# Two-layer transformer: f16 parts for value, output and weight-transpose products, 16-product gate sums, two load queues, and unread products among the first maximum blocks

## What was changed

- Layer 0 attention: the value weights of head pairs 1 to 7 and the output weights are cut into f16 high and low parts; value products and output products (but the last unit's) are three f16 products instead of one fp32 product. The context is cut into parts by ScalarE (high) and GpSimd (low), and the output product comes nine turns behind its sum instead of five. The feed-forward weights are cut into parts before the transposes, which then run on f16; ScalarE copies both parts at once. The `masked` output is bfloat16.
- Gate: the 64 products become 16. The DRAM rows are laid out so that the rows of four heads and 512 queries lie together, and the first unit's loads go out on two queues, SyncE's and ScalarE's. 15 unread products instead of 17 follow the gate sums.
- Layer 1 attention: three unread products instead of four stand at the start, and one of 256 columns stands behind each of the first eight maximum blocks. `identb` is made by GpSimd in the block before.

```diff
-                        due.setdefault(turn + 5, []).insert(0, ("yo", ys[-1][1]))
+                        CAST[turn + 6] = ys[-1][1]
+                        LOW[turn + 7] = ys[-1][1]
+                        due.setdefault(turn + 9, []).insert(0, ("yo", ys[-1][1]))
...
+            pool.wait_ge(s_ldw["v"], 16)
+            pool.tensor_copy(wv_part[0][:, :, :], wv[:, 2:, :]).then_inc(s_hw, 1)
+            pool.wait_ge(s_hw, 3)
+            pool.tensor_tensor(wv_part[1][:, :, :], wv[:, 2:, :], wv_part[0][:, :, :], ALU.subtract).then_inc(s_ws, 1)
...
+            def weight_split(g):
+                pool.wait_ge(s_fh, g + 1)
+                pool.tensor_tensor(raw_part[:, 1, :], weight_rows(g), raw_part[:, 0, :], ALU.subtract).then_inc(s_fl, 1)
...
+            def context_low(u):
+                pool.wait_ge(s_ch, u + 1)
+                pool.tensor_tensor(ctxn_part[:, u % 2, 1, :], ctxn[:, :], ctxn_part[:, u % 2, 0, :], ALU.subtract)\
+                    .then_inc(s_cl, 1)
...
+            def context_high(u):
+                act.wait_ge(s_cx, u + 1)
+                if u >= 2:
+                    act.wait_ge(s_yp, AT["yo", u - 2] + 1)
+                act.activation(ctxn_part[:, u % 2, 0, :], ctxn[:, :], ACT.Copy).then_inc(s_ch, 1)
...
-                    mm = pe.matmul(out[:, t * P:(t + 1) * P], xt[:, (4 * g + t) * P:(4 * g + t + 1) * P],
-                                   wv[:, 2 * p:2 * p + 2, :].rearrange("m h d -> m (h d)"), start=True, stop=True)
+                    for m, (x_at, w_at) in enumerate(((0, 0), (0, 1), (1, 0))):
+                        w = wv_part[w_at][:, 2 * p - 2:2 * p, :].rearrange("m h d -> m (h d)")
+                        mm = pe.matmul(out[:, tokens], x_part[:, g, x_at, tokens], w, start=m == 0, stop=m == 2)
...
-                    for t in range(4):
-                        last = pe.transpose(ps_y[:, t * P:(t + 1) * P], raw[name][:, t, 0:P] if o is None
-                                            else raw[name][:, o, t * P:(t + 1) * P], ident[:, :])
+                    for part in range(2):
+                        for t in range(4):
+                            last = pe.transpose(turned[:, part, t * P:(t + 1) * P], raw_part[:, part, t * P:(t + 1) * P],
+                                                ident16[:, :])
...
-                    pe.wait_ge(s_cx, i + 1)
-                    last = pe.matmul(ps_y[:, :], wo[:, i // NQ, :], ctxn[:, i % 2, :], start=True, stop=True)
+                    pe.wait_ge(s_cl, i + 1)
+                    for m, (w_at, c_at) in enumerate(((0, 0), (0, 1), (1, 0))):
+                        last = pe.matmul(ps_y[:, :], wo_part[w_at][:, i // NQ, :], ctxn_part[:, i % 2, c_at, :],
+                                         start=m == 0, stop=m == 2)
...
-    def load_g(eng, u):
+    def load_g(eng, u, halves=(0, 1)):
...
-            load_g(sp, 0)
+            load_g(sp, 0, (0,))
...
+            act.wait_ge(s_dg, 16 * GATE_STORES)
+            load_g(act, 0, (1,))
...
             for m in (1, 0):
-                for j in range(NJ):
+                for odd in range(2):
                     for t in range(4):
+                        j = 2 * t + odd
                         mm = pe.matmul(ps_g[m][32 * t:32 * t + 32, 0:JB],
-                                       slide[:, m, t, NJ - 1 - j:5 * NJ - 1 - j],
-                                       cgate[:, j * JB:(j + 1) * JB], start=j == 0, stop=j == NJ - 1,
+                                       slide[:, m, 1 - odd:1 - odd + 2 * H1],
+                                       cgate[:, j * JB:(j + 1) * JB], start=odd == 0, stop=odd == 1,
                                        skip_group_check=True)
                 mm.then_inc(s_pp, 1)
-            keep_busy(ps_t, 17)
+            keep_busy(ps_t, 15)
...
-            for _ in range(4):
+            for _ in range(3):
                 pe.matmul(ps_e[:, 1, 1, :], ident[:, :], xt[:, 0:QC], start=True, stop=True)
+            def keep_busy(width):
+                pe.matmul(ps_e[:, 1, 1, QC - width:QC], ident[:, :], xt[:, 0:width], start=True, stop=True)
+
             for n, op in enumerate(BEFORE):
                 ring(op)
+                if n < 2 * NC:
+                    keep_busy(2 * P)
```

More of the change, by code:

```diff
@@ L74, in build @@
         wo = sb("wo", [P, NPAIR, P])
+        wv_part = [sb(f"wv_{part}", [P, H0 - 2, D0], F16) for part in ("hi", "lo")]
+        wo_part = [sb(f"wo_{part}", [P, NPAIR, P], F16) for part in ("hi", "lo")]
         bq = sb("bq", [P, NPAIR])
@@ L91, in build @@
         pv_raw = sb("pv_raw", [P, 2, QC])
-        ctxn = sb("ctxn", [P, 2, QC])
+        ctxn = sb("ctxn", [P, QC])
+        ctxn_part = sb("ctxn_part", [P, 2, 2, QC], F16)
         ones2 = sb("ones2", [P, 2, 32])
@@ L96, in build @@
         later = sb("later", [P, QC])
-        masked = sb("masked", [P, 2, QC])
+        masked = sb("masked", [P, 2, QC], BF16)
         squares = sb("squares", [P, NH, P], BF16)
-        w_stage_t = sb("w_stage_t", [P, QC])
+        raw_part = sb("raw_part", [P, 2, QC], F16)
+        ident16 = sb("ident16", [P, P], F16)
         expo = sb("expo", [P, 2, 3])
@@ L120, in build @@
         s_fl = sem("s_fl")
+        s_id = sem("s_id")
         s_up = sem("s_up")
@@ L147, in build @@
         s_cx = sem("s_cx")
+        s_ch = sem("s_ch")
+        s_cl = sem("s_cl")
         TURNS = [(u, kt) for u in range(NU) for kt in range(4 * (u % NQ) + 4)]
@@ L172, in build, with weight_rows, weight_group @@
         BEND = [sum(4 * (w % NQ + 1) for w in range(u + 1)) for u in range(NU)]
-        def weight_group(g, part):
+        turned = ps_y[:, :].bitcast(F16).rearrange("p (a n) -> p a n", a=2)
+        def weight_rows(g):
+            name, o = FGROUPS[g]
+            return raw[name][:, :, :].rearrange("p o n -> p (o n)") if o is None else raw[name][:, o, :]
+        def weight_group(g):
             name, o = FGROUPS[g]
             if o is None:
-                return wt_part[name][:, part, 0, :], ps_y[:, :]
-            return wt_part[name][:, part, :, o * P:(o + 1) * P], ps_y[:, :].rearrange("p (i q) -> p i q", q=P)
+                return wt_part[name][:, :, 0, :], turned
+            return wt_part[name][:, :, :, o * P:(o + 1) * P], turned.rearrange("p a (i q) -> p a i q", q=P)
         def width(b):
@@ L220, in plan @@
                     if ys[-1][0] == "wt":
-                        SPLIT[turn + 2] = ys[-1][1]
+                        HIGH[turn - 4] = ys[-1][1]
+                        SPLIT[turn - 3] = ys[-1][1]
+                        NORMED.append(turn + 2)
                     if ys[-1][0] == "sum":
                         SCALED[turn + 4] = ys[-1][1]
-                        due.setdefault(turn + 5, []).insert(0, ("yo", ys[-1][1]))
+                        CAST[turn + 6] = ys[-1][1]
+                        LOW[turn + 7] = ys[-1][1]
+                        due.setdefault(turn + 9, []).insert(0, ("yo", ys[-1][1]))
                 turns.append((xs, ys))
@@ L233, in plan @@
             return before, turns, after
-        SCALED, SPLIT = {}, {}
+        SCALED, SPLIT, NORMED, HIGH = {}, {}, [], {}
+        CAST, LOW = {}, {}
         BEFORE, PLAN, AFTER = plan()
@@ L316, in _ @@
                 pool.memset(ones2[:, h, 16 * h:16 * h + 16], 1.0).then_inc(s_cst, 1)
+            pool.tensor_copy(ident16[:, :], ident[:, :]).then_inc(s_id, 1)
             for g in range(4):
@@ new lines, in _ @@
+            pool.tensor_copy(wv_part[0][:, :, :], wv[:, 2:, :]).then_inc(s_hw, 1)
+            pool.wait_ge(s_hw, 3)
+            pool.tensor_tensor(wv_part[1][:, :, :], wv[:, 2:, :], wv_part[0][:, :, :], ALU.subtract).then_inc(s_ws, 1)
+            pool.wait_ge(s_ldw["o"], 48)
+            pool.tensor_copy(wo_part[0][:, :, :], wo[:, :, :]).then_inc(s_hw, 1)
+            pool.wait_ge(s_hw, 4)
+            pool.tensor_tensor(wo_part[1][:, :, :], wo[:, :, :], wo_part[0][:, :, :], ALU.subtract).then_inc(s_ws, 1)
@@ new lines, in weight_split, with weight_norms @@
+            def weight_split(g):
+                pool.wait_ge(s_fh, g + 1)
+                pool.tensor_tensor(raw_part[:, 1, :], weight_rows(g), raw_part[:, 0, :], ALU.subtract).then_inc(s_fl, 1)
+            def weight_norms():
+                pool.wait_ge(s_sq, len(FGROUPS) - 1)
+                pool.tensor_tensor(norms[:, 0:NH, :], norms[:, 0:NH, :], sc_wide[:, :, :], ALU.mult).then_inc(s_nr, 1)
+                pool.wait_ge(s_nr, 1)
+                pool.tensor_tensor(norms[:, 0:NH, :], norms[:, 0:NH, :], sc_wide[:, :, :], ALU.mult).then_inc(s_nr, 1)
+                pool.wait_ge(s_nr, 2)
+                pool.tensor_tensor(norms[:, 4:6, :], norms[:, 2:4, :], norms[:, 2:4, :], ALU.mult).then_inc(s_nr, 1)
+                pool.tensor_tensor(norms[:, 0, :], norms[:, 0, :], norms[:, 1, :], ALU.mult).then_inc(s_nr, 1)
@@ L348, in scale @@
                 pool.wait_ge(s_rb[u % 2], 64 * (u // 2 + 1))
-                if u >= 2:
-                    pool.wait_ge(s_yp, AT["yo", u - 2] + 1)
```

(116 more changed lines are left out.)

4 lines of the change are left out of this document (1 added, 3 removed).

## The computation

```python
x = _layernorm(x + _L0_attn_ref(x, ...))      # 16 heads of 64, causal
x = _layernorm(x + _L0_ffn_ref(x, ...))       # 128 -> 512 -> 512 -> 512 -> 128
x = _layernorm(x + _L1_attn_ref(x, ...))      # 16 heads of 8, with a gate
x = _layernorm(x + _L1_ffn_ref(x, ...))
...
    v = jnp.einsum('bpm,hmd->bphd', x, V_w) + V_b                    # layer 0 attention
    return jnp.einsum('bqhd,hdm->bqm', attn, O_w) + O_b
...
    c = jnp.tanh(mixed_q @ wfq + bfq + (glo @ wfg + bfg))            # layer 1 attention
    c = _split_heads(c)
    p = jnp.sum(c * up[None], axis=-1)
    z = jnp.sum(c * uz[None], axis=-1)
    P = jax.nn.sigmoid(p) * key_len
    Z = jax.nn.sigmoid(z) * key_len
    G = -(j[None, None, None, :] - P[..., None]) ** 2 * 2.0 / Z[..., None] ** 2
    scores = jnp.einsum('bhqd,bhkd->bhqk', q, k) / jnp.sqrt(jnp.float32(D))
    probs = jax.nn.softmax(scores + G, axis=-1)
```

## The kernel as it stood

| | |
|---|---|
| median of 3 runs | 1714.67 us (1713.35 to 1714.8) |
| profiled execution | 1715.76 us, its span 1713.8 us |
| mean granted TensorE clock of it | 0.967 |
| PE / DVE / ACT / POOL busy | 95% / 71% / 63% / 45% of the span |
| block of layer 0 attention ends at | about 827 us of the span |
| block of layer 0 net and gate ends at | about 1007 us of the span |
| the 64 gate products | 984.49 to 991.60 us |
| first maximum block of layer 1 | 1010.86 us |

### One profiled run, no edit

One profiled execution on the slowest core, in us unless ns is written; L12 is line 12 of the kernel. 1 busy time (PEld: TensorE's weight loads), 2 busy tenths in 40 slices (PEclk: granted clock), 3 DMA queues, 4 the chain that ended last, 5 costly groups with the idle time before them and its releaser, 6 DMA issues. The chain is left out here.

```text
span 1713.8 us, 32687 instructions
## 1 busy us (share of the span) xinstructions
PE 1625.4 (95%) x12636; PEld 518.1 (30%) x12636; DVE 1224.6 (71%) x2620; ACT 1074.3 (63%) x1325; POOL 764.4 (45%) x467
## 2 busy tenths in 40 slices
PE   7899999999999999999599999999999999999996
PEld 3232333323232333322244432222222222222232
DVE  6767666675757666671467566889889898888965
ACT  2344544545454545444355546999999899998984
POOL 4578788878788788889324223000300030000012
PEclk8899999999999999999799985999999999999998
DMA  5100000000000000000201460111211122111000
GB/s 118 32 14 14 8 14 14 7 20 8 14 13 14 7 11 17 8 20 7 34 4 47 110 144 2 25 25 25 44 25 25 25 52 37 29 25 25 2 2 25
DMA packets 76509, 46.88 MB, mean 27 GB/s; under 512 B 22270, under 2 KB 75202, under 8 KB 76354
## 3 DMA queue, kind: packets, MB, share of 16 engines
q1 hardware_dynamic: 75010, 43.55, 12.2%
q10 hardware_dynamic: 1344, 1.25, 0.2%
HBM read 25.66 MB, written 9.31 MB: 20 GB/s over the span
## 5 line engine op out<-in xcount | busy, mean ns | idle before, releaser
L1770 ACT ACTIVATE probs<-ps_e 128x1024 f32<-128x1024 f32 x512 | 522.6, 1025 | 61.4 <-PE ps_e L1870 43.5
L369 POOL TENSOR_TENSOR acc<-acc,probs 128x1024 f32<-128x1024 f32 (+3 forms) x256 | 503.5, 1967 | 76.6 <-ACT probs L422 55.0
L422 ACT ACTIVATE probs<-ps_e 128x1024 f32<-128x1024 f32 (+1 forms) x320 | 285.9, 902 | 371.0 <-PE ps_e L591 125.1
L2009 DVE TENSOR_REDUCE maxpart<-ps_r 128x1 f32<-128x512 f32 x722 | 454.2, 683 | 47.0 <-PE ps_r L1842 47.0
L1880 PE MATMUL ps_o<-probs,v 128*9 128x256 f32 (+1 forms) x3952 | 314.3, 390 | 1.3 <-ACT probs L1770 1.3
L608 PE MATMUL ps_o<-probs,v 128*64 128x512 f32 (+3 forms) x1280 | 309.6, 563 | 0.2 <-ACT pv_raw L429 0.2
L1870 PE MATMUL ps_e<-qrows,krows 62*128 62x512 bf16 x1024 | 298.5, 385 | 1.4 <-DMA qrows<-maxrow 1.0
L1842 PE MATMUL ps_r<-krows,qrows 60*128 60x512 bf16 x873 | 289.8, 394 | 2.5 <-DVE maxpart L2009 1.5
L698 DVE TENSOR_REDUCE maxpart<-ps_x 128x2 f32<-128x1024 f32 x192 | 234.5, 1222 | 75.0 <-PE ps_x L516 75.0
L1703 POOL TENSOR_SCALAR nrows<-krows 60x4096 bf16<-60x4096 bf16 x3 | 31.6, 10549 | 323.5 <-DMA krows<-k_rows 323.4
L701 DVE CUSTOM_DVE_ANT_0 masked<-ps_x,later 128x128 f32<-128x128 f32 (+3 forms) x256 | 115.0, 486 | 60.7 <-PE ps_x L516 59.6
(11 more groups left out here) (325 smaller groups left out, 1703.2 us busy)
## 6 DMA issues: line engine op xcount, KB each, us to landing
qrows<-q_rows SPq DMA_DIRECT2D x64, 192.0 KB
rbc<-rden SPq DMA_DIRECT2D x128, 64.0 KB, 2.1
q_rows<-parts_q SPq DMA_DIRECT2D x24, 128.0 KB, 2.4
k_rows<-parts_k SPq DMA_DIRECT2D x24, 128.0 KB, 2.4
krows<-k_rows SPq DMA_DIRECT2D x16, 192.0 KB, 5.0
w_rows<-parts_w SPq DMA_DIRECT2D x6, 256.0 KB, 2.6
qrows<-a_rows SPq DMA_DIRECT2D x64, 24.0 KB
qrows<-w_rows SPq DMA_DIRECT2D x64, 24.0 KB
```

Source lines behind the costliest of these rows:

```text
L369: pool.tensor_tensor(acc[:, u % 2, :, o:], acc[:, u % 2, :, o:], probs[:, turn % RING, :, o:], ALU.add)\
L422: act.activation(probs[:, turn % RING, :, o:], ps_e[:, turn % 2, :, o:], ACT.Exp, scale=1.0 / math.sqrt(D0))\
L1770: act.activation(probs[:, HG * (turn % 2) + hh], ps_e[:, e % 2], ACT.Exp).then_inc(s_ex, 1)
L2009: dve.reduce_max(maxpart[:, at:at + 1], ps_r[:, k, :], AX.X).then_inc(s_bf[k], 1)
```

## Forecast, written ahead of the run

Bounds: TensorE in layer 0 (GpSimd in its tail), the fallen clock at the start of layer 1 attention. Terms -9 - 3 - 14 = -26 us, a third of the clock term taken off: 1693 us, range 1684 to 1706.

## Measured

The kernel needs nearly the same time, 0.22% less.

The change takes 1711.35 us, median of 17 runs (1708.86 to 1715.24), against 1715.25 us of the kernel before in the same comparisons (17 runs, 1713.12 to 1716.41). The ratio is 0.9978 with a 95% interval of 0.9972 to 0.9985: 3.9 us faster, where 22 us were forecast. The profiled execution has a span of 1709.3 us (1713.8 before).

What follows compares the result with a forecast made beforehand.

Steps and rivals of the forecast that it cites:

- layer 0 -9 us: Layer 0 attention: cheaper f16 output, value and transpose products, less about 3 us added to GpSimd's tail; net -9 us.
- gate and loads -3 us: Gate stage and first loads: shorter gate sums -0.6 us, second load queue -1.4 us, one filler less -0.9 us; net -3 us.
- a held clock in the first maximum blocks of layer 1 -14 us: Start of layer 1 attention: fillers keep 2.4 GHz into the joined blocks; -11 us from 32 joins, -3 us in first turns.
- a third for risk: Layer 1 clock term: a third taken off because the clock may fall in the middle of the joins.
- what a full clock is worth in the joins: Joined maximum blocks of layer 1: at 2.4 GHz a join costs VectorE about 0.75 us instead of 1.08; 32 joins, -11 us.
- the fillers were given no price: Plain maximum blocks of layer 1: a 256-column fp32 product behind each keeps TensorE nearly full; no cost was set for it.
- The fall of the clock, the risk that was named: Idle stretch after the gate sums, or joins: clock falls anyway, fillers run at half speed; with GpSimd stalls 1720 us; slower 0.03.
- the 3 us forecast for the first turns: First turns of the layer 1 attention: -3 us from the clock staying at 2.4 GHz.
- 7 for the output products: Layer 0: 31 output products of 1.15 us become three f16 products each, counted at 0.22 us apiece; -7 us.
- 4 for the value groups: Layer 0: 28 value groups of 1.16 us each should take about 1.0 us as twelve short f16 products; -4 us.
- That GpSimd would take 3 us there: Layer 0, last head pair: GpSimd's added pass of about 1.2 us per unit, hidden until then, adds about 3 us.
- The filler that was taken away at the third block's start, forecast at -0.9 us: Start of the third block, layer 1 attention: one unread product less saves 0.9 us, counted within gate and loads.

## Review

### Why the prediction was wrong

It forecast 1693 us from three terms: layer 0 -9 us, gate and loads -3 us, a held clock in the first maximum blocks of layer 1 -14 us, less a third for risk. Measured were 1711.35 us against 1715.25. The traces have in their place: layer 0 -7.2 us; gate and loads 0.1 us up to the third block and 1.4 us more for the unread products at its start; and 0.8 us in sum for fillers, joins and first turns, where -14 had been set.

**The main cause of the outcome.** The gain is layer 0's: the layer 0 part alone made the kernel 5.0 us faster (ratio 0.9971), everything else alone made it 2.2 us slower (1.0013). In the traces layer 0 hands over 7.2 us earlier (4.7 to 7.8 in five profiles), and the head of the layer 1 attention takes 2.3 us longer up to its first product with probabilities: 1.4 us for three unread products at 1.2 GHz, 3.25 us for the eight unread products of 256 columns behind the first maximum blocks (the fillers), and 2.4 us back from the blocks behind them.

**The step that failed: what a full clock is worth in the joins.** The prediction set a join at VectorE's own time, about 0.75 us instead of 1.08 us, and took 11 us for 32 of them. It looked at the longest single operation and not at the ring. In the change the first joins ran at 2.4 GHz with no filler among them; VectorE's joins began

```profile
1014.98 0.69 DVE L2076 CUSTOM_DVE_ANT_0 larger<-ps_r,over 128x512 bf16<-128x512 f32 x1 [0.36 <-ACT over L1858]
...
1015.82 0.69 DVE L2076 CUSTOM_DVE_ANT_0 larger<-ps_r,over 128x512 bf16<-128x512 f32 x1
...
1016.88 0.69 DVE L2076 CUSTOM_DVE_ANT_0 larger<-ps_r,over 128x512 bf16<-128x512 f32 x1 [0.36 <-issue]
...
1017.73 0.69 DVE L2076 CUSTOM_DVE_ANT_0 larger<-ps_r,over 128x512 bf16<-128x512 f32 x1
```

that is, two joins in 1.90 or 1.91 us, 0.95 us each; at 1.2 GHz, later in the same trace, one came every 1.08 us:

```profile
1024.77 0.69 DVE L2076 CUSTOM_DVE_ANT_0 larger<-ps_r,over 128x512 bf16<-128x512 f32 x1 [0.38 <-PE ps_r L1909]
...
1025.85 0.69 DVE L2076 CUSTOM_DVE_ANT_0 larger<-ps_r,over 128x512 bf16<-128x512 f32 x1 [0.38 <-PE ps_r L1909]
```

At 2.4 GHz TensorE in turn stood waiting for VectorE to free a bank:

```profile
1014.67 0.39 PE L1907 MATMUL ps_r<-nrows,qrows 124*128 124x512 bf16 x1 [0.15 <-DVE maxpart L2076]
...
1015.73 0.39 PE L1907 MATMUL ps_r<-nrows,qrows 124*128 124x512 bf16 x1 [0.35 <-DVE maxpart L2076]
```

The full clock is worth 0.13 us per join, not 0.33. The same 0.95 us stands at 2.4 GHz in the profile of the kernel without the layer 0 part (joins at 1021.70, 1023.61 and 1025.52) and in the one with more unread products behind the gate sums. No engine is full at this pace: per join two products take TensorE 0.64 us, the copy takes ScalarE 0.60 and the join with its read-out VectorE 0.77. A join needs two of the three banks, so product, ScalarE's copy, join and the next product follow one another in part. The waits for a bank fit this, but it is argued: no run changed the number of banks. With fillers among the joins the granted clock was 1.00 for nearly all of them, and the stretch still took 30.1 us against 34.4. It holds 28 of the 32 joins, for which the forecast amounts to 9 us; 4.3 us is what the clock gave. Taking a third off for the risk that the clock falls did not mend this: the size was wrong even where the clock stayed.

**A step that failed with it: the fillers were given no price.** The prediction called TensorE "nearly full" with them and added nothing. A plain block took 0.60 us before, set by VectorE; with a 256-column fp32 product behind each it took 0.95 us, set by TensorE:

```profile
1006.15 0.39 PE L1909 MATMUL ps_r<-krows,qrows 60*128 60x512 bf16 x1
1006.46 0.70 PE L2010 MATMUL ps_e<-xt,ident 128*128 128x256 f32 x2
1007.09 0.39 PE L1909 MATMUL ps_r<-krows,qrows 60*128 60x512 bf16 x1
```

From one block to the next 0.31 + 0.63 us. That made the eight blocks 3.25 us longer. Without the fillers the plain blocks took 3.1 us less and the joins 2.0 us more, and the kernel's time did not move (1711.15 against 1711.35 us): they buy at the joins 2.0 us for 3.1 us in front of them.

**The fall of the clock, the risk that was named, came in both places.** The shorter gate sums ended TensorE's work 6.7 us before the next block instead of 0.86 us, and its three unread products took 5.1 us at 1.2 GHz. Six more unread products behind the gate sums left 1.39 us of idle time; the three then took 2.8 us, and the kernel 1707.35 us. Among the joins the clock fell at 1018.5, 5.8 us after the first joined product, and stayed at 1.2 GHz until 1055.9, just before the first products with probabilities; so the 3 us forecast for the first turns were 0.2. The Trainium skill, page "TensorE: Matmul & The Clock Gate", section "A second HAM failure mode: psum-queue depth-cycling", describes a kernel whose short idles between products, as it cycles through PSUM banks, make the clock go up and down. The trace agrees that waits for a bank precede the fall (0.15 and 0.35 us, above), and differs in what follows: here one fall lasted 37 us, with no rise between.

**Layer 0: nearly right in sum, by two errors that cancel.** The forecast was -9 us from products worth 12 us: 7 for the output products, 4 for the value groups, 1 for the weight transposes. (For the output products its own figures, 1.15 us against three times 0.24, give 13 us; it counted about half.) The products gave more than 12, and more was lost behind them than was counted; that the sum came near is luck. From the start of one value group to the next product TensorE takes 0.78 us instead of 1.09 (28 groups, 8.7 us), for an output product 0.75 instead of 1.06 us (31 of them, 9.6 us), for a weight transpose group 0.55 instead of 0.59 us: together 18.7 us. Some 11 us of that are gone again at the handover, and only part by the way that was forecast. One part went to VectorE, which was forecast nowhere; the waits view of TensorE from 60 to 760 us has in the kernel before

```profile
PE ps_x L516 <- DVE maxpart L698: 12.0, 14, 1.9
PE ps_y L495 <- DVE k_lo L732: 3.4, 6, 0.6
```

and in the change

```profile
PE ps_x L572 <- DVE maxpart L763: 21.7, 39, 1.9
```

(us in total, times, longest); with the small ones, 18.9 us of waits became 23.9, so 5 us of faster products turned into waits, above all for row maxima. The other part went in the last pair of heads, where GpSimd was already full. From the copy of unit 29's context to unit 30's the lead fell from 12.6 to 8.1 us; TensorE stood waiting for the low part of the context, and its next products ran at 1.2 GHz:

```profile
769.93 1.01 PE L619 MATMUL ps_y<-ctxn_part,wo_hi 128*128 128x512 f16 x2 [2.74 <-POOL ctxn_part L381]
770.73 0.63 PE L619 MATMUL ps_y<-ctxn_part,wo_lo 128*128 128x512 f16 x1
```

That GpSimd would take 3 us there was forecast; the lead fell by 4.7 us up to the last copy and 5.4 us up to the handover. With the output products put back to fp32 both losses vanish together: the waits of TensorE are 19.3 us (18.9 before), the lead of 9.0 us (value groups and transposes, 9.1 us by the product times) reaches the handover whole,

```profile
819.70 1.09 PE L1170 MATMUL ps_t<-ident,yt 128*128 128x128 f32 x4 [1.28 <-PEq L54]
```

and the kernel takes 1707.56 us. So the parts of the output product save 9.6 us of TensorE's product time and cost slightly more than that; the parts of the value product are the gain. That run took back ScalarE's pass, GpSimd's pass and the later place of the product (nine turns behind its sum instead of five) all at once; which of the three costs how much was not separated.

**Gate and loads: -3 forecast, none seen at the block's start.** From the first gate product to the third block's start it was 22.77 us before and 22.75 us in the change. The 16 gate products end sooner (2.99 us instead of 7.11), and VectorE's chain behind them, as forecast, ends only 0.7 us sooner; the two load queues end their issue in 1.5 us instead of 2.7. But SyncE took 1.37 and 1.58 us for the second and third pair of stores of the `a` rows instead of 0.91 and 1.06, and the loads were issued 1.1 us later after the first gate product (20.65 us instead of 19.54). The slower stores go with the gate part of the change: without it, with the new layer 0, the two pairs took 0.90 and 1.13 us, and with it but the old layer 0 1.19 and 1.62 us. Of that part only the new layout of the rows touches the stores, but it was not tried alone. In this last run, and in the one with fp32 output products, the stretch took 21.9 us; there the first `a` store came 9.5 us after the first gate product instead of 10.4. So 0 to 0.9 us is what the runs allow. The filler that was taken away at the third block's start, forecast at -0.9 us, gave nothing: the three that were left took 5.1 us at 1.2 GHz, where four had taken 3.7.

**What stays open.** In the change's profile the clock fell once more, at the wait for the row maxima before the last unit (0.91 over 1635-1655), and the last context copy but one lost 1.5 us of lead there. Of the eight profiles five have this fall; those of the kernel before, of the change without fillers and of the one with the longer row of unread products do not. How often it falls there was not measured, and part of the 3 to 4 us gained with the longer row of unread products may come from it.

### What to carry to other kernels

Before a higher clock is given a price, ask what the stage would take with it: in this ring of three banks a join came every 0.95 us although the longest operation takes 0.77, and 0.33 us of hope per join was 0.13 us. Work that only keeps an engine busy must fit into its idle time: here that was 0.21 us per plain block, and the filler took 0.63 us. When one stage gets shorter, the unread products that bridge the gap behind it have to grow, not shrink. When products get cheaper at the price of passes on another engine, read the last stretch of the loop as well as the middle: here two engines had the slack in the middle and not at the end.

### What the runs showed of the hardware

- TensorE busy 25.6 of 27 us (1018 to 1045 us of the change) with bfloat16 products on 60 and 124 rows did not bring the clock back from 1.2 GHz; in the kernel without the fillers TensorE was busy 27.0 of the same 27 us, and the clock stayed at 1.2 GHz as well. In the change it came back at 1055.9, 7.1 us after the first score products of the turns and 0.3 us before the first products with probabilities. The windows of the two:

```profile
1018.00:1045.00 27.00, 25.64 (x52) 5.47 (x51) 17.11 (x51) 14.87 (x26) 14.61 (x3) 0.51 0.00 1
1018.00:1045.00 27.00, 27.00 (x55) 5.69 (x54) 16.57 (x49) 14.86 (x28) 14.62 (x3) 0.50 0.05 13
```

- With a 128-column fp32 product added per join it stayed at 2.4 GHz for all but the last of the joins, and was at 1.2 GHz behind a wait of 1.35 us for the row maxima. At the third block's start it stayed at 2.4 GHz behind a wait of 1.39 us between unread products (three of them then took 2.8 us), and was at 1.2 GHz behind one of 6.7 us (5.1 us).
- Twelve f16 products of 128 columns, each with a weight load of its own, took 0.78 us, 0.065 us each; four fp32 products of the same size took 1.09 us, 0.27 us each. So three f16 products replace one fp32 product here at 0.72 of its time, and at 512 columns at 0.71 (0.75 against 1.06 us).
